# Holding back the casts of the heavy matrices until every row chunk of x has landed

### What does this kernel compute?

```
mod = (silu(c) @ wmod).reshape(8, 6, 1, 1024)       # sa, ca, ga, sb, cb, gb
h = layernorm(x) * (1 + ca) + sa
x = x + ga * attention(h)        # gated cumulative sums over tokens, 16 heads of 64
h = layernorm(x) * (1 + cb) + sb
light = gelu(rms_norm(h) @ w1[1024, 512]) @ w2      # every token
s = h @ routing_token            # 50 steps of coordinate descent, then top 1024 of 4096
heavy = gelu(rms_norm(h[sel]) @ hw1[1024, 4096]) @ hw2
x = x + gb * (light + scatter(heavy, sel))
```

### What does the change do?

GpSimd waits for the last load of x on each of the eight semaphores before it issues the first cast. All else is as it was.

```diff
     load_mod("sb", 3)
     e.wait_ge(S["ga_mm"], 2)
     load_mod("gb", 5)
+    for k in range(NXS):
+        e.wait_ge(S["x", k], 16 * (NCH // NXS))
     for p in range(4):
         e.dma_start(T["d_hw1"][p * 256:(p + 1) * 256, :], T["hw1"][p * 256:(p + 1) * 256, :]).then_inc(S["cast1"], 16)
     for p in range(4):
```

### What did one profiled run look like?

The page is one execution under the profiler, slowest core; times in us unless marked ns, Lnnn a source line. Parts: engine busy times, 40 slices in busy tenths (PEclk is TensorE's granted clock), DMA queues, the critical chain, the costliest instruction groups (busy, mean ns, idle before and its releaser), DMA issues.

```text
span 1011.0 us, 15140 instructions; the slowest of 8 cores (1003.1 to 1011.0 us)
## 1 busy us (share of the span) xinstructions
PE 775.5 (77%) x4674; PEld 382.2 (38%) x4674; DVE 540.3 (53%) x1401; ACT 371.5 (37%) x720; POOL 87.9 (9%) x142
## 2 busy tenths in 40 slices
PE   1642879985447989989725577678998999999995
PEld 1621334443224444444412223223434444444442
DVE  2447586883338888877756788888632011000000
ACT  1311345542224564554445645545712320034100
POOL 6202000000000000000021101111122000100001
PEclk9997789999768999999966797979997999999998
DMA  9999999999995000000241125654578301310033
GB/s 175 166 201 227 205 153 127 116 121 118 122 148 158 2 1 1 2 1 1 37 79 42 72 106 180 206 177 151 215 215 255 113 1 21 42 21 1 1 41 42
DMA packets 32976, 102.78 MB, mean 102 GB/s; under 512 B 5377, under 2 KB 6657, under 8 KB 32386
## 3 DMA queue, kind: packets, MB, share of 16 engines
q0 software_dynamic: 17728, 58.99, 37.3%
q1 hardware_dynamic: 14978, 42.80, 12.3%
q10 hardware_dynamic: 192, 0.02, 0.0%
HBM read 108.34 MB, written 46.14 MB: 153 GB/s over the span
## 4 chain that ended last, share of the span: by engine, by line
PE 51%; DVE 19%; issue 14%; another core or an unknown queue 5%; DMA 5%; ACT 2%; DVEq 1%; POOL 1%; ACTq 0%; POOLq 0%
PE pX L1318 6%; PE pCR L1318 5%; PE pX L1185 5%; PE pCR L1185 5%; DMA WVb<-WV 5%; PE pVA L1143 4%; PE pVB L1145 4%; PE pCA L1333 3%; PE pVA L1333 3%; PE pCB L1334 3%; PE pVB L1334 3%; DVE cvt L939 2%; DVE p1s L632 1%; PE pT L1115 1%
## 5 line engine op out<-in xcount | busy, mean ns | idle before, releaser
L1143 PE MATMUL pVA<-WVb,hT 128*128 128x512 bf16 x256 | 100.1, 391 | 0.3 <-DVE big L947 0.3
L1145 PE MATMUL pVB<-WVb,hT 128*128 128x512 bf16 x256 | 100.0, 391 | 0.0
L1185 PE MATMUL pX<-OWb,ob 128*128 128x512 bf16 x256 | 65.5, 402 | 18.1 <-DVE OWb L856 15.9
L455 ACT ACTIVATE crbf<-kk 128x16 bf16<-128x16 f32 x32 | 6.9, 216 | 181.6 <-DVE kk L901 181.6
L1318 PE MATMUL pX<-OWb,x 128*128 128x512 bf16 x256 | 62.2, 387 | 1.6 <-DVE OWb L1071 1.6
L1185 PE MATMUL pCR<-OWb,ob 128*128 128x512 bf16 x256 | 62.1, 386 | 0.0
L1081 DVE TENSOR_TENSOR h<-pVA,Rb 128x512 f32<-128x512 f32 x4 | 2.8, 692 | 109.0 <-PE pVB L1336 109.0
L1318 PE MATMUL pCR<-OWb,x 128*128 128x512 bf16 x256 | 60.8, 380 | 0.0
L620 ACT ACTIVATE WVb<-pX,hcol 128x512 bf16<-128x512 f32 x16 | 11.0, 687 | 98.8 <-PE pX L1318 98.8
L808 DVE BATCH_NORM_STATS2 bn<-x 128x6 f32<-128x512 f32 x32 | 22.0, 687 | 47.2 <-DMA x<-x_in 46.5
L1185 PEld LDWEIGHTS pX<-OWb,ob 128*128 128x128 bf16 x256 | 25.9, 102 | 52.2 <-issue 25.0
(11 more groups left out here) (329 smaller groups left out, 1852.6 us busy)
## 6 DMA issues: line engine op xcount, KB each, us to landing
x<-x_in SPq DMA_DIRECT2D x32, 512.0 KB, 25.3
d_hw<-hw POOLq DMA_DIRECT2D x8, 2048.0 KB, 162.0
y<-x SPq DMA_DIRECT2D x32, 512.0 KB, 4.3
x<-d_hw POOLq DMA_DIRECT2D x8, 2048.0 KB, 14.2
x<-wmod POOLq DMA_DIRECT2D x24, 512.0 KB, 53.6
d_h<-ob SPq DMA_DIRECT2D x16, 256.0 KB, 2.1
WVb<-WV POOLq DMA_DIRECT2D x4, 512.0 KB, 39.9
OWb<-OW POOLq DMA_DIRECT2D x4, 512.0 KB, 72.0
```

Of the source, the lines that this page charges most:

```text
L1143: e.matmul(T["pVA"], T["hT"][:, j * 128:(j + 1) * 128], T["WVb"][:, j * 1024: j * 1024 + 512], start=(j == 0), stop=(j == 7))
L1145: m = e.matmul(T["pVB"], T["hT"][:, j * 128:(j + 1) * 128], T["WVb"][:, j * 1024 + 512: (j + 1) * 1024], start=(j == 0), stop=(j == 7))
L1185: m = e.matmul(T[bank], T["outT"][:, j * 128:(j + 1) * 128], T["OWb"][:, j * 1024 + half * 512: j * 1024 + half * 512 + 512], start=(j == ...
```

### What were the times without the change?

| what | value |
|---|---|
| median of 3 runs | 1011.52 us (1011.21 to 1011.69) |
| profiled execution | 1012.8 us; span of the slowest core 1011.0 us (cores: 1003.1 to 1011.0) |
| TensorE busy | 775.5 us, 77% of the span |
| VectorE busy | 540.3 us, 53% |
| ScalarE busy | 371.5 us, 37% |
| GpSimd busy | 87.9 us, 9% |
| loads of x | 32 of 512 KB, 25.3 us median from issue to landing |
| casts of the heavy matrices | 8 of 2048 KB (bytes written), 162.0 us median from issue to landing |

### What happened to the run time?

The edit saved 4.2% of the run time.

The changed kernel takes 968.6 us (967.99 to 970.55, 4 runs) against 1011.61 us for the kernel before beside it: 43.0 us less, ratio 0.9579, 95% interval 0.9562 to 0.9595. The profiled execution took 968.33 us; its slowest core spans 966.3 us, where the kernel before had 1011.0 us.

The account below looks back on a forecast made before the run. The prediction took the attention chunk loop as bound by its VectorE and TensorE cycle, about 10.7 us a chunk, except at three stops for x. Removing them at cost 0 gave 1011.5 - 45.7 = 965.8, predicted 966 us, range 958 to 975.

Parts of the forecast that it names:

- The three stops go, 45.7 us: Attention half's chunk loop: VectorE's three waits for x at its statistics (14.39, 24.37, 6.92 us) vanish, -45.7 us.
- The last chunk lands at about 225 to 230 us: Loads of x: the last chunk arrives then, before the chunk loop asks for it.
- seven or eight chunks outstanding: Loads of x when the last gate opens, about 207.7 us: some 4 MB left, 20 us at 213 GB/s.
- The casts end near 370 us: GpSimd's held casts: start near 230 us, 16.8 MB at 119 GB/s take 141 us.
- the 230 us forecast: GpSimd's queue: the held casts were expected to start near 230 us.
- Nothing else waits for a transfer in between, cost 0: Between the casts' end and their queue's next transfer at 495.56 us no engine waits for a transfer; cost 0.
- 120 us are spare: Casts' queue: room between their end near 370 us and the next transfer, issued at 495.56 us.
- The side that I named as the strongest way to lose: Casts at half rate or less end after 500 us, delaying the light weights: about 1015 us; slower given 0.02.
- the drop of the total from 213 to 119 GB/s: DMA engines: 213 GB/s between 50 and 100 us, only 119 GB/s when full of casts at 175 to 200 us.

### Why was the prediction right, and where it was not?

The main cause: with the casts issued early, the loads of x were starved, because the DMA engines took the packets of the two queues by turns and the casts' packets were about eight times as large (32 KB against rows of 4 KB; between 170 and 190 us, 78 packets with 2.03 MB of casts against 79 with 0.26 MB of x). VectorE then stopped three times for a chunk of x, 43.3 to 46.5 us a core, and the change removed just these stops. Two runs show that it is this: with the casts issued early as before but in packets of 2 KB the stops vanished and the kernel took 0.9542 of its time before, the change 0.9579; with packets of 16 KB, half the size, 19.3 us of stops were left on the slowest core and the ratio was 0.970.

The stops on the chain of waits of the kernel before, slowest core, from one weighting of the values (L939, once a chunk) to the one four chunks later:

```profile
235.18 0.68 DVE cvt L939
...
238.25 14.39 another core or an unknown queue
...
263.41 24.37 another core or an unknown queue
...
298.62 6.92 another core or an unknown queue
...
323.56 0.69 DVE cvt L939
```

- "The three stops go, 45.7 us" held. On the slowest core of each kernel, these four chunks of the loop took 88.4 us before (235.18 to 323.56 us) and take 43.0 us after (235.84 to 278.81 us): 45.4 us less, within 0.3 us of the stops. TensorE was granted a lower clock while VectorE stood still (0.70 and 0.57 in the mean of two stretches of 25 us, a mix of 1.2 and 2.4 GHz; 1.00, all at 2.4 GHz, in the loop after); as the stops make up the difference, no cost of the clock shows beside them.
- The time was predicted as 966 us and came to 968.6: 43.0 us gained in place of 45.7. Some 0.9 us of that is the choice of core: the sum was taken from the slowest core, whose stops were among the longest, and the mean of the stops over the eight cores is 44.8 us. The mean span fell by 43.5 us (1006.4 to 962.9). Another 0.9 us goes to a wait of TensorE for modulation weights near 120 us, 2.7 us a core in the mean before and 3.6 us after. It lies ahead of the first packets of the casts in both kernels (130.8 us before, 215.3 us after); whether the change has a part in it is open, and so is the rest, about 1 us.
- "The last chunk lands at about 225 to 230 us" was too late: the first cast goes out, freed by the last load, between 206 and 213 us. I had seven or eight chunks outstanding when the last gate opened. With the engines free the earlier ones had landed, and one was left.
- "The casts end near 370 us" held, at about 366 us, but by two errors that cancel: the casts were issued 17 us earlier than the 230 us forecast, and moved at about 110 GB/s where the working had 119 GB/s, the total of casts and x together.
- "Nothing else waits for a transfer in between, cost 0" held: the loop runs at 10.74 us a chunk with the casts beside it, and from the request for the light weights to the end both kernels take the same time (495.56 to 1011.0 us before, 450.84 to 966.3 us after, 515 us each).
- "120 us are spare" was wrong. I measured the room against the 495.56 us at which the kernel before asks for its light weights; but that moment comes forward by what is won, to about 450 us, so some 85 us were left. In a run with one more wait, which held the casts until 365 us, the light weights came behind them, VectorE waited 54.12 us for them, and the kernel took 1020.5 us (1015.04 for the kernel before beside it). The side that I named as the strongest way to lose is real; it lay nearer than I said.
- Not in the prediction: why full DMA engines hit x so hard. The prediction took the drop of the total from 213 to 119 GB/s as the reason. The total was not the point: x got 13 of 116 GB/s (170 to 190 us), and with 2 KB packets 132 of 206 (178 to 190 us). The forecast came out all the same because it takes the casts away whole, and then either reason gives x the engines to itself.

The Trainium skill, "DMA: Bandwidth & Descriptors", section "Queues, rings and completion order", says that each DMA engine goes round the queues that have work, one packet at a time. The trace agrees, if its packets are those of the profile: 78 against 79, with half the size 137 against 135, with 2 KB 440 against 437.

### What carries over to other kernels?

When a load that the loop needs shares the DMA engines with a bulk transfer that nobody needs yet, look at packets and bytes of both queues in that stretch: here a load of small rows beside large contiguous packets got its share by packets, not by bytes. Either hold the bulk transfer until the load is done, or cut its packets to about the size of the load's (2 KB beside rows of 4 KB here); both gave the whole 4%. Whoever holds it must measure the room against the next transfer on the same queue in the kernel as it will be, shortened by the gain.

### What did the runs show of the hardware?

- A cast from DRAM to DRAM of contiguous rows went in packets of up to 32 KB written (62 of 78 packets between 170 and 190 us in the kernel before), though a row is 8 KB or 2 KB. Layouts with gaps cut them: pieces of 16 KB and of 2 KB went in packets of just these sizes.
- Casts alone write 109 to 110 GB/s on a core with all 16 engines busy (98 to 101% of the time by the profile), with 32 KB packets and with 2 KB packets alike. What limits them, the engines or the memory that eight cores share, was not tried.
- The turns were one to one at every size of the casts' packets, so long as both queues had work: 78 against 79 with 32 KB, 137 against 135 with 16 KB, 440 against 437 with 2 KB (178 to 190 us; 676 against 678 between 210 and 230 us).
- A count over a stretch in which one queue moves nothing for a while hides this: with 2 KB packets it is 851 against 470 between 170 and 190 us, because no packet of x moved before 175 us.
